# A two-block recommender kernel: a new order of instructions over four bodies, PSUM pairs by turns, and GpSimd left with the gathers

## What was changed

The program of every engine gets a new order, in which a step spreads over four bodies (n to n+3; STEPS + 3 bodies are run instead of STEPS + 2). The stages of front and back take three PSUM pairs by turns after a fixed table, and each stage waits for the eviction of the stage that held the pair before it. Small products of the last position and of the sums move to the eighth bank (`side`). Semaphores are kept for each half. GpSimd only gathers, 16 tiles at a time for a half. Position sums and key offsets are VectorE's in all steps. The sum for the query mask is made by TensorE (`front_sums`) from the transposed norm. The products for V go through four quarters of the array instead of two. The norms stay on VectorE.

```diff
+        TURNS = (      # stage, half, bodies after the step's first, PSUM pair
+            ("seqT", 0, 0, 1), ("z", 1, 1, 2), ("var", 0, 2, 3), ("seqT", 1, 0, 0),
+            ("V", 0, 0, 1), ("tok", 0, 2, 2), ("K", 1, 0, 0), ("V", 1, 0, 1),
+            ("K", 0, 0, 1), ("xT", 0, 0, 0), ("tok", 1, 2, 1), ("xT", 1, 0, 0),
+            ("Q", 0, 0, 2), ("sums", 0, 0, 3), ("Q", 1, 0, 0), ("S", 0, 0, 2),
+            ("S", 1, 0, 1), ("x2T", 0, 1, 0), ("x2T", 1, 1, 2), ("sums", 1, 0, 3),
+            ("H", 0, 1, 0), ("H", 1, 1, 2), ("PT", 0, 0, 0), ("Y", 1, 1, 2),
+            ("Y", 0, 1, 1), ("z", 0, 0, 0), ("PT", 1, 0, 2), ("centre", 0, 1, 3),
+        )
...
+        def free(eng, stage, i, p):
+            if prior[stage, p, i] is not None:
+                was, q, j = prior[stage, p, i]
+                for done in EVICTED[was]:
+                    eng.wait_ge(done[q], j + 1)
...
         def _(pool):
-            for i in range(DVE_SUMS, STEPS + 1):
-                if i < STEPS:
-                    for u in range(U):
-                        gather(i, u)
-                    for p in range(PR):
-                        placed(i, p)
-                if i - 1 >= DVE_GAINS:
-                    for p in range(PR):
-                        offsets(i - 1, p)
-                    for p in range(PR):
-                        gained(i - 1, p)
+            def gather(i, p):
+                if i > 0:
+                    pool.wait_ge(s_raw[p], i)
+                for u in (2 * p, 2 * p + 1):
+                    for t in range(T):
+                        ...
+            for i in range(STEPS):
+                for p in range(PR):
+                    gather(i, p)
...
         def _(dve):
+            def pre_raw(i, p):
+                dve.wait_ge(s_gath[p], (i + 1) * (2 * T * 16))
+                if i > 0:
+                    dve.wait_ge(p_seqT[p], i)
+                    dve.wait_ge(s_xn[p], i)
+                dve.tensor_tensor(tiles(seq, p), tiles(emb, p), pos_b, ALU.add).then_inc(s_raw[p], 1)
...
-                    dve.tensor_reduce(small(XSUM, p), tiles(xg, p), AX.X, ALU.add).then_inc(s_xsum, 1)
+            def front_qmask(i, p):
+                dve.wait_ge(p_xs[p], i + 1)
+                dve.tensor_scalar(small(QMASK, p), sums(p), 0.0, None, ALU.not_equal).then_inc(s_qm[p], 1)
...
+            # DVE, body n (each call only where its step exists):
+            #  pre_raw, pre_seq(n,0); front_max, front_shift(n-1,0); back_key_sum(n-3,0); front_max(n-1,1);
+            #  back_key_sum(n-3,1); back_key_mask(n-3); front_sum, front_norm(n-1,0); front_shift(n-1,1);
+            #  pre_bn(n,0); front_qmask(n-1,1); last_scores(n-3); front_sum, front_norm(n-1,1);
+            #  back_out(n-2,1); back_out(n-2,0); last_columns(n-2); back_square_sum(n-1,0); last_probs(n-3);
+            #  last_centre(n-2); pre_raw, pre_seq, pre_bn(n,1); last_var(n-2); pre_var(n);
+            #  back_square_sum(n-1,1); back_var(n-1); roots(n); pre_norm(n,0); last_attended(n-3);
+            #  pre_norm(n,1); back_tokens(n-2,0); last_norm(n-2); last_store(n-3); back_norm(n-1,0);
+            #  front_offs(n,1); front_offs(n,0); back_tokens(n-2,1); front_qmask(n,0); back_norm(n-1,1)
...
         def _(act):
+            #  ACT, body n: seqT(n,0); back_z(n-1,1); seqT(n,1); values(n,0); last_turned(n-3); values(n,1);
+            #  keys(n,1); keys(n,0); xT(n,0); xT(n,1); query(n,0); last_affine, last_query(n-2); query(n,1);
+            #  last_weighted(n-2); exp(n,0); last_keep(n-2); x2T(n-1,0); x2T(n-1,1); last_keys(n-2);
+            #  hidden(n-1,0); hidden(n-1,1); exp(n,1); turned(n,0); last_exp(n-2); square(n,0);
+            #  turned(n,1); back_z(n,0); square(n,1)
...
         def _(pe):
             def front_values(i, p):
...
-                            a, b = D * h, D * h + D
-                            last = mm(dbl[p][a:b, W * e + D * c:W * e + D * c + D],
-                                      seqT[a:b, 2 * p + e, D * c:D * c + D], wbd[a:b, WV0, a:b], False)
+                            a, b = D * h, D * (h ^ e)
+                            last = mm(to[b:b + D, W * e + D * c:W * e + D * c + D],
+                                      seqT[a:a + D, 2 * p + e, D * c:D * c + D], wbd[a:a + D, WV0, a:a + D], False)
+            def front_sums(i, p):
+                pe.wait_ge(s_xT[p], i + 1)
+                free(pe, "sums", i, p)
                 for e in range(2):
+                    for j in range(J):
+                        c = T * e + 2 * j
+                        last = mm(sums(p)[:, c:c + 2], xT[:, 2 * p + e, P * j:P * j + P], halves[:, e:e + 2])
+                last.then_inc(p_xs[p], 1)
...
+            #  PE, body n: seqT(n,0); z(n-1,1); last_var(n-2); last_turn(n-3); seqT(n,1); values(n,0);
+            #  tokens(n-2,0); keys(n,1); values(n,1); last_attend(n-3); keys(n,0); xT(n,0); last_back(n-3);
+            #  tokens(n-2,1); xT(n,1); query(n,0); sums(n,0); query(n,1); last_query(n-2); scores(n,0);
+            #  masked(n,0); scores(n,1); last_weighted(n-2); masked(n,1); x2T(n-1,0); x2T(n-1,1); sums(n,1);
+            #  hidden(n-1,0); last_keys(n-2); hidden(n-1,1); last_scores(n-2); turn(n,0); out(n-1,1);
+            #  out(n-1,0); z(n,0); turn(n,1); last_centre(n-1)
+            for n in range(STEPS + 3):
+                body(n)
```

More of the change, by code:

```diff
@@ L50, in sem, with pair @@
             return ctx.enter_context(nc.semaphore(name))
+        def pair(name):
+            return [sem(f"{name}{p}") for p in range(PR)]
         dbl = [ctx.enter_context(nc.psum_tensor(f"dbl{i}", [P, 2 * W], F32)) for i in range(4)]
@@ L54, in build @@
         lo, hi = banks[:4], banks[4:]
-        turned = dbl[2]
         spare = banks[6]
+        side = banks[7]
         ident = sb("ident", [P, P])
@@ L127, in build @@
         s_idx = sem("s_idx")
[L128 to L135, removed]
+        s_gath = pair("s_gath")
+        s_raw = pair("s_raw")
+        s_seq = pair("s_seq")
+        s_stat = pair("s_stat")
+        s_xn = pair("s_xn")
+        s_offs = pair("s_offs")
+        p_seqT = pair("p_seqT")
+        s_seqT = pair("s_seqT")
+        p_K = pair("p_K")
+        s_K = pair("s_K")
+        p_V = pair("p_V")
+        s_V = pair("s_V")
+        p_xT = pair("p_xT")
+        s_xT = pair("s_xT")
+        p_Q = pair("p_Q")
+        s_Q = pair("s_Q")
+        p_xs = pair("p_xs")
+        s_qm = pair("s_qm")
+        p_S_half = pair("p_S_half")
+        p_S = pair("p_S")
+        s_max = pair("s_max")
+        s_S = pair("s_S")
+        s_exp = pair("s_exp")
+        s_esum = pair("s_esum")
+        s_rec = pair("s_rec")
+        s_inv = pair("s_inv")
+        s_P = pair("s_P")
+        p_PT = pair("p_PT")
+        s_PT = pair("s_PT")
+        p_z_half = pair("p_z_half")
+        p_z = pair("p_z")
+        s_z = pair("s_z")
+        s_sq = pair("s_sq")
+        s_ss = pair("s_ss")
+        s_zn = pair("s_zn")
+        p_x2T = pair("p_x2T")
+        s_x2T = pair("s_x2T")
+        p_H = pair("p_H")
+        s_H = pair("s_H")
+        p_Y = pair("p_Y")
+        s_seq2T = pair("s_seq2T")
+        p_seq2 = pair("p_seq2")
+        s_seq2 = pair("s_seq2")
+        s_ksum2 = pair("s_ksum2")
         s_rsq = sem("s_rsq")
@@ L273, in each, with sums @@
             return row.unsqueeze(1).broadcast_to([P, 2 * T, D])
-        gain_b = each(gain_row[:, :])
         pos_b = each(pos2[:, :])
         eye_b = diag_k[:, 0:D].unsqueeze(1).broadcast_to([P, 2 * T, D])
[L278 to L300, removed]
+        SUMS = 2 * LC
+        def sums(p):
+            return side[:, SUMS + 2 * T * p:SUMS + 2 * T * p + 2 * T]
+        TURNS = (
+            ("seqT", 0, 0, 1), ("z", 1, 1, 2), ("var", 0, 2, 3), ("seqT", 1, 0, 0),
[6 rows of a table added]
+        )
+        EVICTED = {
+            "seqT": (s_seqT,), "K": (s_K,), "V": (s_V,), "xT": (s_xT,), "Q": (s_Q,), "S": (s_S,), "PT": (s_PT,),
+            "z": (s_sq, s_z), "x2T": (s_x2T,), "H": (s_H,), "Y": (s_seq2T,), "tok": (s_seq2,),
+            "sums": (s_qm,), "centre": ((c_cen,),), "var": ((c_var,),),
+        }
+        home = {(stage, p): dbl[d] for stage, p, k, d in TURNS}
+        prior = {}
+        holder = {}
+        for n in range(STEPS + max(t[2] for t in TURNS)):
+            for stage, p, k, d in TURNS:
+                if 0 <= n - k < STEPS:
+                    prior[stage, p, n - k] = holder.get(d)
+                    holder[d] = stage, p, n - k
+        def free(eng, stage, i, p):
[3 more added lines that the diff above has]
+                    eng.wait_ge(done[q], j + 1)
         n_const = [0]
@@ L463, in _ @@
             n_rsq = [0]
[L465 to L473, removed]
-                v, y, t = rows_of(VAR), rows_of(RSTD), rows_of(TMP)
-                step(dve.tensor_scalar(y.bitcast(I32), v.bitcast(I32), 1, None, ALU.logical_shift_right))
-                step(dve.tensor_scalar(y.bitcast(I32), y.bitcast(I32), -1.0, RSQRT_MAGIC, ALU.mult, ALU.add))
-                for _ in range(3):
```

(307 more changed lines are left out.)

615 lines of the change are left out of this document (183 added, 432 removed).

## The program it belongs to

```python
seq = (item_emb[ids] + pos_emb) * mask
for i in range(2):
    q = layernorm(seq, ln1)
    x = mha(q, seq, Wq, Wk, Wv) + q        # causal, key mask, query mask
    res = layernorm(x, ln2)
    seq = (relu(res @ W1 + b1) @ W2 + b2 + res) * mask
return layernorm(seq, lnf)[:, -1] @ out_item_emb.T     # (512, 25000)
```

## Where the time went without the edit

| What | Value |
| --- | --- |
| Time, median of 3 | 795.03 us (791.22 to 796.36) |
| Profiled execution: its time / its span | 794.65 us / 792.9 us |
| TensorE busy | 490.5 us (62%), mean granted clock 0.812 |
| VectorE busy | 490.3 us (62%) |
| GpSimd busy | 357.1 us (45%) |
| ScalarE busy | 267.3 us (34%) |
| Chain that ended last | VectorE 37%, TensorE 33%, DMA 13%, issue 7%, ScalarE 5%, GpSimd 4% |
| Store stage | from 650.6 us to the end |

### Its profile

One profiled execution on the slowest core, in us unless ns is written; L12 is line 12 of the kernel. 1 busy time (PEld: TensorE's weight loads), 2 busy tenths in 40 slices (PEclk: granted clock), 3 DMA queues, 4 the chain that ended last, 5 costly groups with the idle time before them and its releaser, 6 DMA issues.

```text
span 792.9 us, 13312 instructions
## 1 busy us (share of the span) xinstructions
PE 490.5 (62%) x5472; PEld 306.7 (39%) x5472; DVE 490.3 (62%) x965; ACT 267.3 (34%) x365; POOL 357.1 (45%) x319
## 2 busy tenths in 40 slices
PE   0027673784676567758848756767463457776763
PEld 0014551661463255346526525625422223332321
DVE  3437978878866877588578687756334354433442
ACT  0014362263144225415523522541231133333432
POOL 6777778788778774775778301130000001001000
PEclk9999597798695879869687877986675569999898
DMA  5687542352350420231132000030000029999998
GB/s 100 26 25 27 25 25 22 23 24 19 24 22 5 27 24 2 22 25 10 15 24 19 1 1 2 2 104 1 1 1 0 1 102 406 398 400 390 397 399 315
DMA packets 27388, 68.51 MB, mean 86 GB/s; under 512 B 8304, under 2 KB 8944, under 8 KB 27328
## 3 DMA queue, kind: packets, MB, share of 16 engines
q0 software_dynamic: 9792, 14.81, 23.0%
q1 hardware_dynamic: 17536, 52.86, 17.2%
HBM read 16.44 MB, written 51.20 MB: 85 GB/s over the span
## 4 chain that ended last, share of the span: by engine, by line
DVE 37%; PE 33%; DMA 13%; issue 7%; ACT 5%; POOL 4%; SPq 1%; DVEq 0%; POOLq 0%; ACTq 0%
PE dbl L963 24%; DMA scores_out<-HT 12%; PE dbl L968 9%; POOL emb L354 4%; DVE xn L540 4%; DVE seq L628 2%; DVE zq L603 2%; DVE seq L497 2%; DVE att L575 2%; DVE st L573 2%; DVE stat L505 2%; DVE seq2T L611 1%; DVE st L581 1%; DVE att L588 1%; DVE st L594 1%
## 5 line engine op out<-in xcount | busy, mean ns | idle before, releaser
L354 POOL DMA_INDIRECT emb<-item_emb,idx x256 | 262.9, 1027 | 80.8 <-issue 76.2
L400 POOL DMA_DIRECT2D emb<-items_t x13 | 7.1, 549 | 165.8 <-PE dbl L963 165.8
L963 PE MATMUL dbl<-emb,att 64*128 64x500 f32 x208 | 53.0, 660 | 19.7 <-DVE KT L754 12.7
L754 DVE COPY KT<-dbl 128x500 f32<-128x500 f32 x25 | 17.0, 679 | 76.6 <-DMA scores_out<-HT 74.3
L963 PE MATMUL dbl<-HT,wbd 64*64 64x512 f32 x128 | 23.6, 818 | 64.1 <-DVE seq2T L611 64.1
L963 PE MATMUL dbl<-placed_emb,att 64*128 64x500 f32 x192 | 48.5, 648 | 22.5 <-DVE KT L754 22.5
L968 PE MATMUL dbl<-ident,seq 128*128 128x128 f32 x128 | 25.0, 359 | 53.1 <-DVE seq L497 53.1
L573 DVE TENSOR_REDUCE st<-dbl 128x16 f32<-128x1024 f32 x16 | 19.5, 1220 | 54.5 <-PE dbl L963 50.8
L818 ACT ACTIVATE seqT<-dbl 128x1024 f32<-128x1024 f32 x16 | 16.4, 1028 | 106.3 <-PE dbl L968 106.3
L373 POOL TENSOR_TENSOR xg<-xn,gain_row 128x1024 f32<-128x1024 f32 x10 | 27.9, 2794 | 48.6 <-DVE xn L543 48.6
L594 DVE TENSOR_REDUCE st<-HT 128x16 f32<-128x1024 f32 x16 | 19.5, 1220 | 40.2 <-ACT HT L833 35.9
(11 more groups left out here) (188 smaller groups left out, 1202.1 us busy)
## 6 DMA issues: line engine op xcount, KB each, us to landing
scores_out<-KT SPq DMA_DIRECT2D x25, 500.0 KB, 5.2
scores_out<-V SPq DMA_DIRECT2D x25, 500.0 KB, 5.7
scores_out<-QT SPq DMA_DIRECT2D x25, 500.0 KB, 6.4
scores_out<-HT SPq DMA_DIRECT2D x25, 500.0 KB, 8.0
emb<-item_emb,idx POOLq DMA_INDIRECT x256
emb<-items_t POOLq DMA_DIRECT2D x13, 250.0 KB, 6.0
placed_emb<-items_t POOLq DMA_DIRECT2D x12, 250.0 KB, 6.2
zq<-tri_c SPq DMA_DIRECT2D x1, 384.0 KB, 3.5
```

Of the source, the lines that this page charges most:

```text
L354: pool.indirect_dma_start(out=emb[:, u, D * t:D * t + D], out_offset=None, in_=item_emb, in_offset=bass.IndirectOffsetOnAxis(ap=idx[:, col ...
L754: dve.tensor_copy(ost[k * NT + t][:, 0:NB], banks[2 * t][:, 0:NB]).then_inc(o_even, 1)
L963: return pe.matmul(o, l, r, start=start, stop=True, skip_group_check=True)
```

## A guess before measuring

The prediction took waits in a fixed order, no engine, to bound the steps with gathers. From 795 us it took 104 for eight bodies and added 22 for the drain: 713 us, 8 times in 10 between 680 and 765.

## Measured

Faster: a run takes 19.8% less time than it did.

The changed kernel takes 637.7 us (median of 4, 633.8 to 644.6) against 793.6 us before: a ratio of 0.802, with a 95% interval of 0.796 to 0.808. The profiled execution has a span of 631.4 us against 792.9 us. TensorE's mean granted clock over the span is 0.912, 0.812 before.

A forecast was written before the change was run, and what follows sets the result against it.

The forecast's parts named there:

- What bounds the steps: In the eight steps with gathers, no engine but waits in a fixed order bound; about 16 us of a 66.19 us step.
- VectorE's load: Per step, four wide passes of about 1.22 us added, two sums (2.4 us) and some 5 us contention gone: about 47 us.
- The length of a body: A body over three PSUM pairs by turns takes 53 us: VectorE's 47 and some 6 of remaining waits.
- The saving in eight bodies: Eight bodies each save 13 us, 104 us in all.
- The drain: At the end, one more partial body to drain costs about 22 us.
- The strongest way to the other side: New order blocks TensorE or VectorE on late inputs; bodies stay 66 us, about 817 us; slower by over 1%: 0.12.

## Review

### Why the prediction was right in direction and wrong in size

**The main cause.** The change makes the kernel 156 us faster because the new order of the three engines' programs, together with PSUM pairs taken by turns, removes the waits that VectorE and TensorE had for each other. A step fell from some 66 to 46.9 us, by 19 us, while VectorE's load in it fell by 4 (49.6 us busy before, 45.35 after). With the old order put back and all else kept the kernel took 802.8 us, with the fixed pairs put back alone 743.6 us, with both 825.3 us; with both changed it takes 637.7 us. The rest of the change does not pay in the old order: 825.3 us lie 32 us above the kernel before. What V in quarters of the array and TensorE's sums are worth in the new order was not tried.

**What bounds the steps: right.** The prediction said that waits in a fixed order, and no engine, set the 66 us of a step, and that GpSimd's arithmetic was not the cause. VectorE was busy for 49.6 of the 66 us and waited 15.4 us for TensorE and ScalarE, TensorE nearly 22 us for VectorE. With GpSimd's arithmetic taken away in the old order the kernel still took 785.5 us, with steps of 65.0 to 67.4 us.

**VectorE's load: right.** Forecast were about 47 us in a step, by four added wide passes, two removed and some 5 us of contention gone. Busy are 45.35 us, and 46.85 us with the gaps between dependent instructions. The subtraction for the first norm went from a mean of 2.30 to 1.22 us and the compare from 3.03 to 0.18 us.

**The length of a body: wrong, and the first step that failed.** The prediction added 6 us of remaining waits to VectorE's 47, without a row that gave them, and took 53 us. A full body takes 46.85 us, and the waits are not there: from 100 to 370 us VectorE waited once, for 4.0 us. With one 1.25 us pass of VectorE made twice in each half the kernel took 20.9 us more, the full price of 16 passes. So VectorE's load alone sets a body. Three pairs that rotate, and an order in which an instruction's input was made well ahead of it, left nothing over; with the pairs fixed again 12 us of waits on average came back in each step.

**The saving in eight bodies: 144 us, not 104.** VectorE computes the norms' inverse roots once in each body, in both kernels for the same parts of the same three steps, so from one such chain to the next is one body, like for like. Before and after, the windows are the first eight bodies, the ninth, and what is left to the last result of the steps (window; length, busy time and instructions of TensorE, its weight loads, VectorE, ScalarE, GpSimd; TensorE's granted clock; DMA share; GB/s):

```profile
57.83:565.80 507.97, 348.11 (x4856) 239.39 (x4848) 374.27 (x712) 196.73 (x230) 306.32 (x254) 0.80 0.27 19
565.80:600.35 34.55, 18.29 (x124) 10.09 (x124) 15.59 (x32) 7.88 (x14) 0.00 (x0) 0.71 0.00 1
600.35:617.51 17.16, 8.29 (x57) 4.68 (x58) 4.66 (x17) 3.41 (x10) 0.00 (x0) 0.50 0.00 0
...
53.83:417.82 363.99, 327.08 (x5061) 225.35 (x5055) 332.23 (x726) 193.44 (x230) 230.80 (x225) 0.94 0.37 27
417.82:437.31 19.49, 12.43 (x122) 7.07 (x120) 15.37 (x33) 7.21 (x13) 0.00 (x0) 1.00 0.00 1
437.31:457.40 20.09, 12.09 (x108) 7.62 (x107) 9.94 (x26) 4.00 (x11) 0.00 (x0) 0.61 0.00 1
```

The prediction took 13 us off each of eight bodies. They went from 508.0 to 364.0 us, 18 us off each: 40 us of the 75 us by which the forecast of 713 us missed. The saving is uneven, where the prediction took all eight bodies for 66 us: a full body in the middle lost 19 us, the first two, which hold less work and took 47.3 and 58.7 us before, lost 0.8 and 15.5 us.

**The drain: wrong, and the second step that failed.** The prediction charged 22 us for one more partial body at the end, again without a row. What is left after the ninth body, where the extra body lies, grew by 2.9 us only (17.16 to 20.09), and the ninth body, for which the prediction had no saving, lost 15.1 us (34.55 to 19.49): VectorE is busy for 15.4 us in it, as for 15.6 before, and idle for 4 us in place of 19. Together that is 34 us more of the 75. A body more in the loop's count is not a body more of time: on VectorE the kernel before spread a step over four bodies too, because its first sums and statistics ran a body ahead, those of step 0 before the loop.

**The strongest way to the other side: did not happen.** I had named a new order that blocks VectorE or TensorE by late inputs, with bodies of 66 us and 817 us in all. The new order did not; the old one does so when it is given the rest of the change, with steps of 68.5 us (802.8 us, pairs by turns) and 71.7 us (825.3 us, fixed pairs).

**GpSimd: its arithmetic cost little before, and would cost much now.** With the position sums put back on GpSimd alone the changed kernel took 683.3 us. Gathers take about 1.34 us each with their issue, 43 us for the 32 of a step, and two sums of 2.4 to 2.9 us bring GpSimd to 48 or 49 us, above VectorE's 46.9 us. The load is not all of the 45.6 us: of the 37 us that VectorE waited for the sums, 22.9 fell in one wait in step 1, where the first half's sum stood behind the second half's gathers. In the old order, where a step had 66 us, taking GpSimd's arithmetic away gave 9 us. In the changed kernel the next limits stand close to VectorE's 46.9 us: the gathers' 43 us, and TensorE's 43.4 us busy.

**Pairs by turns.** The Trainium skill's page "Perfetto Trace Analysis", section "Matmuls" under optimizing tensor performance, says that independent groups of matmuls should rotate through PSUM banks so that the eviction of one overlaps the next group's matmuls. The runs agree in the new order, where the turns are worth 105.9 us, and hardly in the old one, where they are worth 22.5 us: there TensorE's longest waits in a step, 9.2 and 5.7 us, were for operands that VectorE made late, so the next group could not begin with its bank free either.

### What to carry to other kernels

When two engines show waits for each other in the same step and neither is busy for the whole of it, look at the order of their programs and at the buffers they share together: here either one alone gave 22.5 or 81.7 us, both 187.6 us on the same base. After such a change a step can fall to the busiest engine's load with its gaps, as it did here, so sum that engine's passes, and charge remaining waits only where you can name them. Estimate the drain body by body, from the busy time of the engine that sets it: an extra body in the loop's count added 2.9 us here, and the bodies of the drain shrink with the waits as the others do.

### What the runs showed of the hardware that I had not expected

A VectorE pass can take nearly three times as long beside a GpSimd pass. In the changed kernel with the position sums put back on GpSimd, VectorE's mask multiplication, 1.22 us elsewhere, took 3.39 us when it met GpSimd's second sum (timelines of both engines; start, length):

```profile
145.22 3.39 DVE L475 TENSOR_TENSOR seq<-held,mask 128x1024 f32<-128x1024 f32 x1 [3.34 <-POOL held L372]
...
142.72 4.81 POOL L372 TENSOR_TENSOR held<-emb,pos 128x1024 f32<-128x1024 f32 x2
```

The Trainium skill's page "SBUF — State Buffer", section "Who interferes with whom", says that a VectorE instruction with two inputs in SBUF contends with a GpSimd instruction that reads SBUF. The trace agrees: the pass that met the GpSimd sum took 3.39 us, the same pass without one 1.22 us.

The same matmuls cost TensorE less where its granted clock was higher. In a step it was busy for 46.20 us at a mean granted clock of 0.79 of full speed, and is busy for 43.42 us at 0.94, although it got 32 matmuls more (3.8 us). Part of that is V in four quarters of the array: 4.2 us for 128 matmuls before and 2.4 us after, and 2.3 us also in the old order with fixed pairs, at 0.79. The rest fits the clock, which no run here changed alone: with the changed kernel's matmuls a step's busy time was 50.31 us at 0.79 (old order, fixed pairs), 45.61 at 0.88 (new order, fixed pairs) and 43.42 at 0.94.
